# Value products of two query tiles at once in a distance-bias attention, with a shorter bias row and a reordered first attention

**Trace summary.** How to read it: one execution, slowest core, us unless ns; L and a number is a source line. 1 busy time by engine, 2 the same in 40 slices (tenths; PEclk the granted TensorE clock), 3 DMA queues, 4 the chain that set the end, 5 groups by cost and what they waited for, 6 DMA issues and landing times. The chain is left out here.

```text
span 3193.5 us, 53490 instructions
## 1 busy us (share of the span) xinstructions
PE 2660.0 (83%) x20324; PEld 1604.8 (50%) x20324; DVE 2000.0 (63%) x3423; ACT 1606.6 (50%) x3179; POOL 1289.8 (40%) x1591
## 2 busy tenths in 40 slices
PE   5667899999999995767666767999686999987998
PEld 3455577777777762545343643333442222235766
DVE  8673576767676767673577446666367888852223
ACT  3443566666666654552354424656211777763433
POOL 5561566666666655351245205666001333310000
PEclk7887899999999997888888878999697999998999
DMA  3000110101010101000000003000002200000000
GB/s 129 28 2 1 32 25 20 27 20 25 20 27 20 24 1 40 1 0 11 26 1 0 8 16 113 31 34 20 2 0 84 82 23 27 27 1 2 1 0 13
DMA packets 40137, 77.19 MB, mean 24 GB/s; under 512 B 8456, under 2 KB 14093, under 8 KB 38638
## 3 DMA queue, kind: packets, MB, share of 16 engines
q1 hardware_dynamic: 39918, 74.23, 7.6%
HBM read 47.26 MB, written 8.39 MB: 17 GB/s over the span
## 5 line engine op out<-in xcount | busy, mean ns | idle before, releaser
L1385 POOL TENSOR_TENSOR l_probs<-l_probs,l_row_inv 128x1024 f32<-128x1024 f32 x256 | 479.3, 1893 | 290.6 <-DVE l_row_inv L1493 290.6
L2487 DVE TENSOR_REDUCE l_lowest<-bank 128x1 f32<-128x1024 f32 (+7 forms) x512 | 486.8, 984 | 155.8 <-PE bank L2399 81.9
L2562 ACT ACTIVATE l_probs_T<-bank 128x512 f32<-128x512 f32 (+3 forms) x896 | 439.6, 555 | 268.1 <-PE bank L2417 265.0
L1505 DVE CUSTOM_DVE_ANT_0 l_probs<-bank,l_neg_bias 128x1024 f32<-128x1024 f32 x256 | 303.3, 1222 | 209.3 <-PE bank L1415 209.3
L1564 ACT COPY l_probsT<-bank 128x512 f32<-128x512 f32 x256 | 149.9, 586 | 298.8 <-PE bank L1432 298.8
L1554 ACT ACTIVATE l_probs<-l_probs,l_neg_max 128x1024 f32<-128x1024 f32 x256 | 292.6, 1146 | 13.3 <-DVE l_neg_max L1505 9.7
L2396 PE MATMUL bank<-l_k_rows,l_q_rows 72*128 72x512 bf16 (+2 forms) x896 | 270.4, 375 | 26.7 <-DMA l_q_rows<-l_parts_q 20.8
L2417 PE MATMUL bank<-l_q_rows,l_k_rows 120*128 120x512 bf16 (+3 forms) x896 | 261.6, 361 | 21.7 <-POOL l_q_rows L2322 18.7
L1432 PEld LDWEIGHTS bank<-ident,l_probs 128*128 128x128 f32 x2048 | 220.3, 141 | 101.6 <-POOL l_probs L1385 88.7
L1415 PE MATMUL bank<-l_k,l_q 64*128 64x512 f32 x1024 | 259.7, 626 | 8.7 <-DVEq L48 4.4
L2434 PE MATMUL bank<-l_probs_T,l_v_pair 128*32 128x512 f32 (+3 forms) x1792 | 251.1, 560 | 11.6 <-issue 4.3
(11 more groups left out here) (323 smaller groups left out, 4591.9 us busy)
## 6 DMA issues: line engine op xcount, KB each, us to landing
l_rot_across<-l_rot SPq DMA_DIRECT2D x256, 64.0 KB, 2.0
l_k_rows<-l_parts_k SPq DMA_DIRECT2D x64, 144.0 KB
l_q_rows<-l_parts_q SPq DMA_DIRECT2D x192, 48.0 KB
f_coef<-in_L_up_weights SPq DMA_DIRECT2D x3, 1536.0 KB, 11.5
f_coef<-in_L_down_weights SPq DMA_DIRECT2D x9, 512.0 KB, 3.5
f_w<-in_L_w SPq DMA_DIRECT2D x2, 2304.0 KB
l_parts_q<-l_parts SPq DMA_DIRECT2D x4, 768.0 KB, 4.2
l_parts_k<-l_parts SPq DMA_DIRECT2D x12, 256.0 KB, 4.6
```

The source lines that it names most:

```text
L1385: nc.gpsimd.tensor_tensor(p, p, rinv[:, u:u + 1].broadcast_to([P, L]), ALU.mult).then_inc(p_full.sem, 1)
L1505: nc.vector.tensor_tensor_reduce(probs[:, n % RING, j, :], slots[j][:, :], nbias[:, odd, j, c0:c0 + L], 1.0, HUGE, ALU.add, ALU.min, nmax[ ...
L2487: v_.tensor_reduce(low[:, j, 0, qt:qt + 1], s_slot[place["scores", p, n] % 2][:, 0:seen(qt)], AX.X, ALU.min).then_inc(s_free, 1)
L2562: nc.scalar.activation(pT[:, slot_of(t - 1, n), c0:c1], ring[bank][:, c0 - half * 512:512], ACT.Exp, scale=-1.0).then_inc(e_full, 1)
```

**Old kernel.**

| what | value |
|---|---|
| time, median of 3 runs | 3200.72 us (3199.37 to 3201.84) |
| the profiled execution's own time | 3195.3 us |
| its span in the profile | 3193.5 us |
| mean granted clock of TensorE | 0.903 |
| TensorE busy over the span | 2660.0 us (83%) |
| VectorE, ScalarE, GpSimd busy | 2000.0, 1606.6, 1289.8 us |
| value products of the second layer's attention | 362.3 to 1188.3 us of the span |
| TensorE busy from 400 to 1100 us | all of it, at a granted clock of 1.00 |
| TensorE busy from 100 to 300 us (first layer) | 144.03 us, clock 0.91 and 0.80 |

**Task.**

```python
def butterfly(y, weights, dim):
    lead = y.shape[:-1]
    for stage in range(weights.shape[0]):
        s = 2 ** stage
        nb = dim // (2 * s)
        yr = y.reshape(*lead, nb, 2, s)
        a, b = yr[..., 0, :], yr[..., 1, :]
        w = weights[stage].reshape(nb, s, 2, 2)
        na = w[..., 0, 0] * a + w[..., 0, 1] * b
        nb2 = w[..., 1, 0] * a + w[..., 1, 1] * b
        y = jnp.stack([na, nb2], axis=-2).reshape(*lead, dim)
    return y

# layer 0 attention: 16 heads of 8, segments of 64 tokens; each segment attends to itself and,
# with weight 1/4 each, to every fourth key of the segments at -2, -1, 1, 2 (five softmaxes)
x = layernorm(x + out @ Wo + bo)
# layer 0 feed-forward, 9 butterfly stages on 512 channels
h = butterfly(x @ W_exp + b_exp, up_weights, 512)
h = gelu(h + up_bias)
x = layernorm(x + butterfly(h, down_weights, 512) @ W_con + b_con + down_bias)
# layer 1 attention: 16 heads of 64
q, k, v = split(x @ qkv_w.T)
q, k = rope(q, c, s), rope(k, c, s)
kb = -maximum(bias_p, 0.01) * log1p(maximum(bias_a, 0.01) * abs(i - j))
attn = softmax(q @ k.T / 8 + kb)
x = layernorm(x + (attn @ v) @ out_w.T)
# ... layers 1 (feed-forward), 2 and 3
```

**Patch.** The bias row is split over 8 partitions of 64 channels for the first six butterfly stages, written to device memory, read back as one row and put through the last three; it has coefficient loads of its own. In the first attention the value products and the copy behind them move one step later, ahead of the jobs and transposes of the step. In the second layer's attention the turned probabilities of two tiles stand side by side, and the value products of both are made after the odd one, with 256 columns; the norm is made inside the last turns.

```diff
     PARTS = 2 * L0_STAGES
+    ROW_PARTS, ROW_STAGES = 8, 6
...
         self.tmp, self.tmp_row = sb("tmp", [P, 2, L0_HID]), sb("tmp_row", [1, 2, L0_HID])
+        RP, RS = self.ROW_PARTS, self.ROW_STAGES
+        self.row, self.row_tmp = sb("row_parts", [RP, 2, L0_HID // RP]), sb("row_parts_tmp", [RP, 2, L0_HID // RP])
+        self.row_coef = sb("row_parts_coef", [RP, RS, 1024 // RP])
+        self.top_coef = sb("row_top_coef", [1, L0_STAGES - RS, 1024])
+        self.row_dram = k.nc.dram_tensor("f0_bias_row", (L0_HID,), F32, kind="Internal").ap()
+        self.row_loaded, self.row_stored, self.row_back = (k.sem("f0_row_" + n, ctx) for n in (
+            "loaded", "stored", "back"))
...
         sp.dma_start(self.up[:, 0, :], d["L0_ffn_W_exp"]).then_inc(self.loaded, 16)
-        sp.dma_start(self.upb[:, 0, :], d["L0_ffn_b_exp"]).then_inc(self.loaded, 16)
...
+    def load_row(self, sp, d):
+
+        sp.dma_start(self.row[:, 0, :], d["L0_ffn_b_exp"]).then_inc(self.row_loaded, 16)
+        sp.dma_start(self.row_coef[:, :, :].rearrange("p s c -> p (s c)"), d["L0_row_coef"]).then_inc(self.row_loaded, 16)
+        sp.dma_start(self.top_coef[:, :, :].rearrange("p s c -> p (s c)"), d["L0_row_top_coef"]
+                     ).then_inc(self.row_loaded, 16)
+
+    def join_row(self, sp):
+
+        sp.wait_ge(self.own_row, 3 * self.ROW_STAGES)
+        sp.dma_start(self.row_dram.rearrange("(p c) -> p c", p=self.ROW_PARTS), self.row[:, self.ROW_STAGES % 2, :]
+                     ).then_inc(self.row_stored, 16)
+        sp.wait_ge(self.row_stored, 16)
+        sp.dma_start(self.upb[:, self.ROW_STAGES % 2, :], self.row_dram.unsqueeze(0)).then_inc(self.row_back, 16)
+
     def load_down(self, sp, d):
 
         for n in range(L0_STAGES):
             stage = L0_STAGES - 1 - n
             sp.wait_ge(self.own, 3 * n + 2)
-            sp.wait_ge(self.own_row, 3 * n + 2)
...
-        if pass_ and n % 6 == 0:
+        if pass_ == 1 and n % 6 == 0:
...
+    def row_part(self, eng, own, n):
+
+        stage = n // 2
+        if stage < self.ROW_STAGES:
+            self.step(eng, own, self.ROW_PARTS, self.row, self.row_tmp, self.row_coef[:, stage, :], False, stage, n)
+        else:
+            self.step(eng, own, 1, self.upb, self.tmp_row, self.top_coef[:, stage - self.ROW_STAGES, :], False, stage, n)
+
     def part(self, eng, own, pass_, n):
 
-        rows, buf, tmp = ((P, self.down, self.tmp), (P, self.up, self.tmp), (1, self.upb, self.tmp_row))[pass_]
         down = pass_ == 0
+        stage = L0_STAGES - 1 - n // 2 if down else n // 2
+        self.step(eng, own, P, self.down if down else self.up, self.tmp, self.coef[:, n // 2, :], down, stage, n)
+
+    def step(self, eng, own, rows, buf, tmp, coef, down, stage, n):
+
+        s, width = 2 ** stage, buf.shape[-1]
         n, sums = divmod(n, 2)
-        stage = L0_STAGES - 1 - n if down else n
-        s = 2 ** stage
         own.wait()
         if sums:
-            dst = buf[0:rows, (n + 1) % 2, :].rearrange("p (n o s) -> p o n s", o=2, s=s)
-            t = tmp[0:rows, :, :].rearrange("p i (o n s) -> p i o n s", o=2, s=s)
+            dst = buf[:, (n + 1) % 2, :].rearrange("p (n o s) -> p o n s", o=2, s=s)
+            t = tmp[:, :, :].rearrange("p i (o n s) -> p i o n s", o=2, s=s)
             own.done(eng.tensor_tensor(dst, t[:, 0], t[:, 1], ALU.add))
             return
-        src = buf[0:rows, n % 2, :].rearrange("p (n i s) -> p n i s", i=2, s=s)
-        nb = L0_HID // (2 * s)
-        w = self.coef[0:rows, n, :].rearrange("p (o i n s) -> p o i n s", s=s, o=2, i=2)
+        src = buf[:, n % 2, :].rearrange("p (n i s) -> p n i s", i=2, s=s)
+        nb = width // (2 * s)
+        w = coef.rearrange("p (o i n s) -> p o i n s", s=s, o=2, i=2)
         for i in range(2):
-            t = tmp[0:rows, i, :].rearrange("p (o n s) -> p o n s", o=2, s=s)
+            t = tmp[:, i, :].rearrange("p (o n s) -> p o n s", o=2, s=s)
             own.done(eng.tensor_tensor(t, src[:, :, i, :].unsqueeze(1).broadcast_to([rows, 2, nb, s]),
                                        w[:, i] if down else w[:, :, i], ALU.mult))
...
-        jobs_at[R * tg + R + LAG].insert(0, ("Y", tg))
+        jobs_at[R * tg + R + LAG].append(("Y", tg))
...
                     mm.then_inc(s_full, 1)
-                for kind, tg in jobs_at[m]:
-                    job(kind, tg)
-                u = m - LAG
-                if 0 <= u < U:
+                if LAG < m <= U + LAG:
+                    u = m - LAG - 1
                     tg = u // R
-                    pe.wait_ge(d_ready, 2 * u + 2)
-                    for i in range(4):
-                        n = 4 * u + i
-                        if n >= 2:
-                            pe.wait_ge(t_taken, n - 1)
-                        for t in range(GROUP):
-                            mm = pe.transpose(t_bank[n % 2][:, t * P:(t + 1) * P], probs[:, u % RING, i, t, :],
-                                              k.ident[:, :])
-                        mm.then_inc(t_full, 1)
                     if u % R == 0:
                         pe.wait_ge(dve_took, done_by["V1", tg])
                     if u >= 1:
@@ -761,6 +791,19 @@
                     if u == U - 1:
                         for g in range(NG - 1):
                             norm.tensor(pe, g)
+                for kind, tg in jobs_at[m]:
+                    job(kind, tg)
+                u = m - LAG
+                if 0 <= u < U:
+                    pe.wait_ge(d_ready, 2 * u + 2)
+                    for i in range(4):
+                        n = 4 * u + i
+                        if n >= 2:
+                            pe.wait_ge(t_taken, n - 1)
+                        for t in range(GROUP):
+                            mm = pe.transpose(t_bank[n % 2][:, t * P:(t + 1) * P], probs[:, u % RING, i, t, :],
+                                              k.ident[:, :])
+                        mm.then_inc(t_full, 1)
...
-            row_parts = {-1: range(0, 6), 0: range(6, 10), 1: range(10, 14), 2: range(14, 18)}
+            row_parts = {-1: range(0, 2 * mats.ROW_STAGES), 0: range(2 * mats.ROW_STAGES, mats.PARTS)}
...
+                if m == 0:
+                    for n in row_parts[0]:
+                        mats.row_ready(dve, n)
+                        mats.row_part(v_, row, n)
                     row.wait()
...
             for m in range(STEPS + 1):
+                u = m - LAG - 1
+                if 0 <= u < U:
+                    act.wait_ge(o_full, u + 1)
+                    if u % R == 0 and u >= R:
+                        act.wait_ge(job_full, number["Y", u // R - 1] + 1)
+                    nc.scalar.copy(oT[:, u % R, :], o_bank).then_inc(o_taken, 1)
...
-                            act.wait_ge(o_full, u)
                         nc.scalar.copy(probsT[:, i, :], t_bank[n % 2][:, :]).then_inc(t_taken, 1)
                 if m < U:
                     act.wait_ge(shifted, 2 * m + 2)
                     nc.scalar.activation(flat(m), flat(m), ACT.Exp).then_inc(e_done, 1)
-                if 0 <= u < U:
-                    act.wait_ge(o_full, u + 1)
-                    if u % R == 0 and u >= R:
-                        act.wait_ge(job_full, number["Y", u // R - 1] + 1)
-                    nc.scalar.copy(oT[:, u % R, :], o_bank).then_inc(o_taken, 1)
...
-def norm_tokens(k, name):
-
...
-            probsT = sb("probsT", [P, 2, 2, L])
+            probsT = sb("probsT", [P, 2, 2, TPB, 2, P])
...
+                passed, own_norm = sm("passed"), sm("own_norm")
+                norm = TokenNorm(k, c3, "l1n")
...
                         def values(n, back):
 
-                            it, bv, c0 = turn_of(hp, b, back), (b - back) % 2, (n % 4) * P
+                            it, bv, c0 = turn_of(hp, b, back), (b - back) % 2, (n % 4 - 1) * P
                             pe.wait_ge(t_act.sem, t_act.at(it, 2 * n + 1))
                             pe.wait_ge(t_dve.sem, t_dve.at(it, 2 * n + 1))
-                            if n == 0:
+                            if n == 1:
                                 pe.wait_ge(v_ready.sem, v_ready.at(it, 1))
-                            if n % 4 == 0:
+                            if n % 4 == 1:
                                 pe.wait_ge(o_taken.sem, o_taken.at(it, n // 4 - 1))
                             for t in range(TPB):
                                 for j in range(2):
 
-                                    mm = pe.matmul(o_bank[j * L1_D:(j + 1) * L1_D, c0:c0 + P],
+                                    mm = pe.matmul(o_bank[j * L1_D:(j + 1) * L1_D, c0:c0 + 2 * P],
                                                    v[:, bv, t, j * L1_D:(j + 1) * L1_D],
-                                                   probsT[:, n % 2, j, t * P:(t + 1) * P],
-                                                   start=n % 4 == 0 and t == 0,
```

(60 more changed lines are left out.)

**After the run.** The edit cost 1.6% of the run time.

| | before | after |
|---|---|---|
| time, median | 3200.05 us (3198.53 to 3201.84) | 3251.36 us (3250.13 to 3253.36) |
| ratio to before | | 1.0161 (95% interval 1.0143 to 1.0178) |
| span of the profiled execution | 3193.5 us | 3250.4 us |
| mean granted clock of TensorE | 0.903 | 0.909 |
| first scores of the second layer's attention start | 333.8 us | 314.1 us |

The change makes the kernel 1.6% slower. The last three rows cut the spans: the first layer is 19.7 us shorter (333.8 - 314.1), the attention from first to last scores 81.8 us longer (921.9 - 840.1), the way from there to the next part 5.2 us shorter (30.1 - 35.3), and all that follows is equal at 1984.3 us. -19.7 + 81.8 - 5.2 = 56.9 us, the difference of the spans.

A forecast was written before the change was run, and what follows sets the result against it. In the distance-bias attention TensorE was taken as busy for nearly every stretch at full granted clock, with short steps held by the first scores' bank. 3200.7 + 91 - 33 = 3259 us, range 3225 to 3291.

The forecast's parts named there:

- the width: Second layer's attention: value products of two tiles together take 3.65 us, not 3.80, through half the instructions and weight loads.
- the bias row: Short row: 18 operations like 0.64 us copies of 512 elements become 64-element ones, an early wait goes; minus 8 us.
- the norm: Folded into the second layer's attention loop, removes part of TensorE's 8.4 us wait on normalised tiles and a block border; minus 9.
- Long and short steps: Second layer's attention: four steps grow 1.75 us each, four give back about 1.3 together; net 5.7 a turn, plus 91 us.
- The first attention: Moving value products behind the next scores recovers some 16 us of VectorE's 25.9 us idle before its reductions.

**Why the prediction was right, and where its terms were off.**

The prediction said 3259 us (3225 to 3291), 58 us above the kernel before. It is 3251.36 us, 51.3 above. The loss comes by the mechanism that was named; three of the smaller terms (the width, the bias row, the norm) rested on a reason that failed or left something out.

**The main cause.** The second layer's attention goes through 16 turns of eight steps. A step makes the scores of one query tile and does one job (a projection for the next turn, or an output product) that writes the bank of the first head's scores. Value products of two tiles in every second step make the kernel slower since the other steps, now without value products, can't use the time: the next scores wait until VectorE or ScalarE has read the job's result out of that bank. Before, the value products hid that wait. With value products of one tile in every step, and all the rest of the change kept, the kernel took 3170.46 us instead of 3251.36: the pairs alone cost 80.9 us, and TensorE's wait ahead of the scores was 4.3 us instead of 93.0. With the pairs kept and the bank read 0.9 us sooner in two short steps of eight, the time fell by 24.4 us; the same reordering in the kernel before changed nothing (ratio 1.0002, 0.9992 to 1.0012).

**Long and short steps, plus 91 us predicted, plus 81.8 measured in the trace.** Right in mechanism and nearly in size. The long steps, with the products of two tiles, were put at +1.75 us each and measured +1.7 (8.3 against 6.6). Short steps, with none, were to give back at most 0.2 us with an output product (measured about 0.1), 0.4 with a rotary projection (6.20 us, 0.4) and 0.7 with a value projection (5.78 us, 0.85). The 0.7 was an estimate without a row behind it. A full turn grew from 52.9 to 58.25 us, 5.35 instead of 5.7. Sixteen such turns would be 85.6 us; the steps at both ends of the attention lack value products or jobs and grow less.

The Trainium skill, Perfetto Trace Analysis, section Matmuls, says that independent groups of matmuls should rotate through different PSUM banks, so that ScalarE and VectorE empty one while the next group runs. This trace agrees: job and scores share a bank, and once nothing stood between them TensorE idled 1.73 us in a step with an output product.

**The gain from wider products, 0.15 us a pair predicted, 0.19 measured.** The size was near, the reason was wrong: the gain was to come from half as many instructions and weight loads. The same two tiles one after the other in 128 columns took 3.65 us, against 3.61 in 256 and 3.80 in two steps: doubling the width saves 0.04 us, joining the two groups 0.15. The kernel with narrow pairs took 3259.38 us, so the width isn't where the loss lies. The same section of Perfetto Trace Analysis in the Trainium skill prefers larger matmuls to smaller ones where possible; here the gain from 128 to 256 columns is that 0.04 us in 3.65.

**The first attention, minus 16 us for its order.** This term held: with the old order put back the kernel took 3270.80 us, 19.4 more, and the second layer's first scores came 16.9 us later (the granted clock over the first 314 us was lower as well, 0.78 against 0.81; its share isn't separated). VectorE's wait for scores was 36.4 us with the old order and 22.8 with the new, TensorE's for a copy of probabilities 12.3 and 2.3.

**The bias row, minus 8 us.** What the short row brings at the start of the second layer is 2.8 us by one trace of the long row and 7.2 by another, so its size isn't resolved. The reasons failed in two steps. The price was wrong: eighteen operations of 0.64 us each were to become much shorter. In the trace they took 1.5 us each before (26.9 us in all) and over 1 us each after (19.3 us), since GpSimd was at work on the other matrices (last section); that the difference is still near 8 us is luck. And VectorE's time was taken as time off the end. All the row's operations together fell from 40.1 to 25.1 us, but in the same order of the first attention VectorE's wait for scores grew from 25.9 to 36.4 us, and so most of the gain was waited away. The short row also has six stages ahead of the first maxima where the long one had three, and these start at 36.0 us instead of 33.4.

**The norm, minus 9 us predicted, minus 5.2 measured.** From the last addition to the next part the time fell from 18.8 to 10.1 us, 8.7 less, as said. The prediction left out that the last pair has to be finished after the last scores: from there to the last addition it now takes 20.0 us instead of 16.5. With value products in every step the way from the last scores to the next part was 28.0 us, against 35.3 before and 30.1 with the pairs.

By the medians the pairs cost 80.9 us, the order brought 19.4, and 51.3 leaves 10.2 for row and norm together, against 91, 16 and 17 predicted. The sum is near in part by luck: the pairs cost 10 us less than predicted, row and norm brought 7 less.

**What to carry to other kernels.**

When work is gathered from two steps into one, ask what the emptied step then waits for. Read from the timeline when its last buffer is released, counted from the step's start; if that comes later than the engine's own work, it and not the busy time is the step's new length. If the gathered work also hid a wait, leave it spread, or first move the release forward (here an addition ahead of two copies was worth 24 us) and see what is left. Work taken off an engine counts only where that engine isn't waiting anyway: here VectorE lost 15 us of work and gained 10.5 us of waiting.

**What the runs showed of the hardware.**

- Value products of 128 and of 256 columns cost nearly the same for each column at a granted clock of 1.00: 64 instructions with 64 weight loads took 3.65 us, 32 with 32 took 3.61. Half of the weight loads were worth no more than that 0.04 us, so they cost next to nothing here.
- One tile's products between other work took 1.90 us, but two tiles' in one run 3.65 and not 3.80: breaking one run into two costs about 0.15 us here. Its mechanism wasn't tested.
- TensorE fell from all busy to 90% busy between 400 and 1100 us, with gaps of 1 to 1.7 us in every second step, and its granted clock stayed at 1.00.
- VectorE's operations of the butterfly stages on 8 x 64 elements lasted as long as GpSimd's on 128 x 512 beside them. The timeline of the kernel after:

```profile
16.40 0.35 DVE L568 TENSOR_TENSOR f_row_parts_tmp<-f_row_parts,f_row_parts_coef 8x64 f32<-8x64 f32 x2 [0.62 <-PEq L293]
...
24.18 1.27 POOL L561 TENSOR_TENSOR f_up<-f_tmp 128x512 f32<-128x512 f32 x1
24.21 1.31 DVE L561 TENSOR_TENSOR f_row_parts<-f_row_parts_tmp 8x64 f32<-8x64 f32 x1
25.53 2.55 POOL L568 TENSOR_TENSOR f_tmp<-f_up,f_coef 128x512 f32<-128x512 f32 x2
25.56 2.59 DVE L568 TENSOR_TENSOR f_row_parts_tmp<-f_row_parts,f_row_parts_coef 8x64 f32<-8x64 f32 x2
```

The first two took 0.35 us together. Beside GpSimd's stages one takes about 1.3 us and starts 0.03 us after one of GpSimd, whose own take 1.27. Operations of 512 elements on one partition, in the kernel before, took some 1.6 us beside GpSimd and 0.67 to 0.68 us alone, and GpSimd's beside them 1.6 to 1.7. So an eighth of the elements in a row saved about 0.3 us of 1.6 there, far from the fourfold that the operations differ by alone. The groups by line over the whole run, the long row before and the short row after:

```profile
L529 DVE TENSOR_TENSOR f_tmp_row<-f_up_bias_row,f_coef 1x512 f32<-1x512 f32 x18 | 27.5, 1563 | 2.5 <-DMA f_coef<-in_L_up_weights 2.3
L522 DVE TENSOR_TENSOR f_up_bias_row<-f_tmp_row 1x512 f32<-1x512 f32 x9 | 12.6, 1395 | 0.3
```

```profile
L568 DVE TENSOR_TENSOR f_row_parts_tmp<-f_row_parts,f_row_parts_coef 8x64 f32<-8x64 f32 x12 | 11.8, 1018 | 0.8 <-PEq L293 0.6
L561 DVE TENSOR_TENSOR f_row_parts<-f_row_parts_tmp 8x64 f32<-8x64 f32 x6 | 7.5, 1251 | 0.2
L568 DVE TENSOR_TENSOR f_tmp_row<-f_up_bias_row,f_row_top_coef 1x512 f32<-1x512 f32 x6 | 3.8, 674 | 0.1
L561 DVE TENSOR_TENSOR f_up_bias_row<-f_tmp_row 1x512 f32<-1x512 f32 x3 | 2.0, 679 | 0.1
```

The Trainium skill, GPSIMD Engine Reference, section Specifications, says that GpSimd shares its SBUF interfaces with VectorE and contends with VectorE instructions that have two SBUF inputs. These have two, and the lock step in the trace agrees; no run here took GpSimd's work away to prove it.
